# A transformer tower on one core: token ids and positions reach the one-hot comparisons through TensorE instead of DRAM

### What is the reference?

```
h = token_W[x] * (x != 0) + position(x)
h = h + attention0(layernorm(h))
h = h + routed_ffn(layernorm(h))
h = h + attention1(layernorm(h))
h = h + mixture_of_8_experts(layernorm(h))
```

### What was edited?

The two DRAM tensors, their writes and the 32 loads go. The pack's head now also holds an identity matrix, a selector sel (row 4s+t belongs to sequence s) and a mask mod (row 4s+t has a 1 in column t), and pe four times, shifted by 32 rows for each of four sequences (HOTS); the pack's pieces are issued right behind the head.

TensorE turns idn, a matmul with the identity, so that row 4s+t of a bank holds the ids of sequence s, slot t. VectorE multiplies this by the mask (blocks) to a matrix IDX of 128 x 512 that has one non-zero block in each row. A matmul of IDX with one selector column, repeated 128 times, spreads the ids of one sequence over 128 partitions in PSUM (spread_ids); the comparison reads them there. Positions go the same way (PDX), but one matmul with the selectors of four sequences, 32 partitions each, spreads four sequences at once (spread_pos), and one comparison makes OP for all four; the position product is then three matmuls with the table part whose rows belong to that member of the four.

The embedding is written out for all 32 sequences. It uses banks 6 and 7; the products use banks 0, 1 and 5 in two steps, after sequences 7 and 17; low_weights comes ahead of products. first_norms stands at sequences 24, 26, 28 and 30, and the first turn after embedding 28.

The core of the difference, with all that is named below:

```diff
-EARLY = 16
+EARLY = 8
+CENTRE, LOWER, FUSE, FUSED, NORM = 8, 15, 17, 20, 24
 CONSTS = 7
...
-HEAD = [("tok", D), ("pe", D), ("iota", 1), ("row", 1)]
+HEAD = [("tok", D), ("pe", HOTS * D), ("iota", 1), ("row", 1), ("ident", P), ("sel", NSEQ), ("mod", NT)]
...
-
-            sp.wait_ge(ids_ready, 1)
-            sp.dma_start(ids_dram.rearrange("s (p t) -> p s t", t=NT),
-                         idn[:, :].rearrange("p (s t) -> p s t", t=NT)).then_inc(ids_out, 16)
-            sp.wait_ge(pos_ready, 1)
-            sp.dma_start(pos_dram.rearrange("s (p t) -> p s t", t=NT),
-                         posn[:, :].rearrange("p (s t) -> p s t", t=NT)).then_inc(pos_out, 16)
-            sp.wait_ge(ids_out, 16)
-            sp.wait_ge(pos_out, 16)
...
-                sp.dma_start(idb[:, slot, :, :],
-                             ids_dram[rows, :].unsqueeze(0).to_broadcast([P, LOAD, SEQ])).then_inc(ids_in[slot], 16)
-                sp.dma_start(posb[:, slot, :, :],
-                             pos_dram[rows, :].unsqueeze(0).to_broadcast([ROWS, LOAD, SEQ])).then_inc(pos_in[slot], 16)
...
             step = -(-(width - n_head) // PIECES)
-            pieces = [(a, min(a + step, width)) for a in range(n_head, width, step)]
-            for k in range(NSEQ // LOAD):
-                load_ids(k)
-                if LOADS <= k + 1 < LOADS + PIECES:
-                    a, b = pieces[k + 1 - LOADS]
-                    sp.dma_start(W[:, a:b], pack[:, a:b]).then_inc(pack_in, 16)
+            for a in range(n_head, width, step):
+                b = min(a + step, width)
+                sp.dma_start(W[:, a:b], pack[:, a:b]).then_inc(pack_in, 16)
             sp.dma_start(route_sb[:, :], route).then_inc(route_in, 16)
...
-                sc_.activation(hb(i), bank[par][:, 0:NT * D].rearrange("p (t d) -> p t d", t=NT),
+                sc_.activation(hb(i), bank[6 + i % 2][:, 0:NT * D].rearrange("p (t d) -> p t d", t=NT),
                                ACT.Copy).then_inc(h0_ready, 1)
 
+            act.wait_ge(head_in, 16)
+            sc_.activation(IB[:, :], w("ident"), ACT.Copy).then_inc(early_set, 1)
+            sc_.activation(SELB[:, :], w("sel"), ACT.Copy).then_inc(early_set, 1)
+            sc_.activation(SELP[:, :, :], w("sel").unsqueeze(2).to_broadcast([P, NSEQ, NSEQ]),
+                           ACT.Copy).then_inc(early_set, 1)
...
                     evac_x(s, 0, 0)
+                    for i in range(NSEQ - 2, NSEQ):
+                        embed(i)
...
+            def blocks(dst, src):
+
+                return v.tensor_tensor(dst[:, :, :], src[:, 0:P].unsqueeze(1).to_broadcast([P, NT, P]),
+                                       over(w("mod"), P), ALU.mult)
...
             dve.wait_ge(tok_in, 16)
+            dve.wait_ge(head_in, 16)
             v.tensor_copy(idn[:, :], tk[:, :]).then_inc(ids_ready, 1)
...
+            dve.wait_ge(ids_turned, 1)
+            blocks(IDX, bank[0]).then_inc(idx_ready, 1)
...
-            dve.wait_ge(head_in, 16)
...
-            tables = W[:, a:a + 2 * D].rearrange("p (a d) -> p a d", a=2)
+            tables = W[:, a:a + (1 + HOTS) * D].rearrange("p (a d) -> p a d", a=1 + HOTS)
             link(v.tensor_copy(T3[:, :, 0, :], tables))
...
-            link(v.tensor_tensor(T3[:, :, 2, :], rest[:, :, :], T3[:, :, 1, :], ALU.subtract))
-            for k in range(PARTS):
-                rows = slice(k * NSEQ, (k + 1) * NSEQ)
-                v.tensor_copy(TP[rows, :], T3[rows, 1, k, :]).then_inc(parts_ready, 1)
+            v.tensor_tensor(T3[:, :, 2, :], rest[:, :, :], T3[:, :, 1, :], ALU.subtract).then_inc(parts_ready, 1)
 
             def one_hots(i):
...
+                if i % HOTS == 0:
+                    q = i // HOTS
+                    dve.wait_ge(pos_spread, q + 1)
+                    if q >= 2:
+                        dve.wait_ge(emb_ready, i - HOTS)
+                    v.tensor_scalar(OP[:, q % 2, :], bank[4][:, :], w("row"), None, ALU.is_equal).then_inc(op_ready, 1)
+                dve.wait_ge(ids_spread, i + 1)
                 if i >= HOTS:
                     dve.wait_ge(emb_ready, i - HOTS + 1)
-                v.tensor_scalar(OH[:, i % HOTS, :].rearrange("k (t p) -> k t p", t=NT),
-                                idb[:, at_[0], at_[1], :].rearrange("k (p t) -> k t p", t=NT),
-                                w("iota"), None, ALU.is_equal).then_inc(oh_ready, 1)
-                v.tensor_scalar(OP[:, i % HOTS, :].rearrange("k (t p) -> k t p", t=NT),
-                                posb[:, at_[0], at_[1], :].rearrange("k (p t) -> k t p", t=NT),
-                                w("row", ROWS), None, ALU.is_equal).then_inc(op_ready, 1)
+                v.tensor_scalar(OH[:, i % HOTS, :], bank[2 + i % 2][:, :], w("iota"), None,
+                                ALU.is_equal).then_inc(oh_ready, 1)
+
+            dve.wait_ge(pos_turned, 1)
+            blocks(PDX, bank[1]).then_inc(pdx_ready, 1)
...
             for i in range(NSEQ):
                 one_hots(i)
-                if i == EARLY + 2:
+                if i == CENTRE:
                     centre_weights()
-                if i == EARLY + 4:
+                if i == LOWER:
+                    low_weights()
+                if i == FUSED:
                     products()
-                if i == EARLY + HIGHS + 4:
-                    low_weights()
-                if i >= NSEQ - 4:
-                    first_norms(a0, i - (NSEQ - 4))
+                if NORM <= i < NORM + 8 and i % 2 == 0:
+                    first_norms(a0, (i - NORM) // 2)
...
-            pe.wait_ge(parts_ready, PARTS)
...
+            pe.wait_ge(early_set, 2)
+            pe.wait_ge(ids_ready, 1)
+            mm(bank[0][:, 0:P], idn[:, :], IB[:, :], start=True, stop=True).then_inc(ids_turned, 1)
+
+            def spread_ids(i):
+                if i >= 2:
+                    pe.wait_ge(oh_ready, i - 1)
+                mm(bank[2 + i % 2][:, :], SELB[:, i:i + 1].to_broadcast([P, P]),
+                   IDX[:, :, :].rearrange("k t p -> k (t p)"), start=True, stop=True).then_inc(ids_spread, 1)
+
+            def spread_pos(q):
+                if q >= 1:
+                    pe.wait_ge(op_ready, q)
+                else:
+                    pe.wait_ge(early_set, 3)
+                mm(bank[4][:, :], SELP[:, q * HOTS:(q + 1) * HOTS, :].rearrange("k s j -> k (s j)"),
+                   PDX[:, :, :].rearrange("k t p -> k (t p)"), start=True, stop=True).then_inc(pos_spread, 1)
+
+            pe.wait_ge(idx_ready, 1)
+            spread_ids(0)
+            spread_ids(1)
+            pe.wait_ge(pos_ready, 1)
+            mm(bank[1][:, 0:P], posn[:, :], IB[:, :], start=True, stop=True).then_inc(pos_turned, 1)
+            pe.wait_ge(pdx_ready, 1)
+            spread_pos(0)
+            pe.wait_ge(parts_ready, 1)
+
+            def embed(i):
+                q, member = i // HOTS, i % HOTS
...
                 for t in range(NT):
-                    o = bank[slot % 2][:, t * D:(t + 1) * D]
+                    o = bank[6 + i % 2][:, t * D:(t + 1) * D]
                     cols = slice(t * P, (t + 1) * P)
                     for k in range(PARTS):
-                        mm(o, OH[:, slot, cols], T3[:, 0, k, :], start=(k == 0), stop=False)
-                    last = mm(o, OP[:, slot, cols], TP[:, :], start=False, stop=True)
+                        mm(o, OH[:, member, cols], T3[:, 0, k, :], start=(k == 0), stop=False)
+                    for k in range(PARTS):
+                        last = mm(o, OP[:, q % 2, cols], T3[:, 1 + member, k, :], start=False, stop=(k == PARTS - 1))
                 last.then_inc(emb_ready, 1)
...
+                if i + 2 < NSEQ:
+                    spread_ids(i + 2)
+                if member == 0 and i + HOTS < NSEQ:
+                    spread_pos(q + 1)
+
+            def plain_products():
+                pe.wait_ge(pack_in, 16 * PIECES)
+                pe.wait_ge(idx_ready, 1)
+                pe.wait_ge(pdx_ready, 1)
+                a = at["wx"][0]
+                mm(bank[0][:, :], w("ct", D + 1), W[0:D + 1, a:a + SEQ], start=True, stop=True)
+                mm(bank[1][:, :], w("ct", D + 1), W[0:D + 1, a + SEQ:a + WIDE], start=True, stop=True)
+                mm(bank[5][:, 0:HID + NEXP1], w("ct", D + 1), W[0:D + 1, a + WIDE:a + WIDE + HID + NEXP1],
+                   start=True, stop=True).then_inc(prod_ready, 1)
+
+            def fused_products():
+                pe.wait_ge(centred, FIXED)
+                pe.wait_ge(high_set, HIGHS)
+                pe.wait_ge(low_set, LOWS)
+                mm(bank[0][:, 0:P], w("wq0", D), w("wk0", D), start=True, stop=True)
+                mm(bank[1][:, 0:P], w("wq1", D), w("wk1", D), start=True, stop=True)
+                mm(bank[5][:, 0:D + 1], w("wv", D + 1), w("wo1", D + 1), start=True, stop=True)\
+                    .then_inc(fused_ready, 1)
...
+            for i in range(NSEQ):
+                embed(i)
+                if i == EARLY - 1:
```

(6 more changed lines are left out.)

130 lines of the change are left out of this document (51 added, 79 removed).

### Where does the old version spend its time?

How to read it: one execution, slowest core, us unless ns; L and a number is a source line. 1 busy time by engine, 2 the same in 40 slices (tenths; PEclk the granted TensorE clock), 3 DMA queues, 4 the chain that set the end, 5 groups by cost and what they waited for, 6 DMA issues and landing times.

```text
span 1013.3 us, 20527 instructions
## 1 busy us (share of the span) xinstructions
PE 927.8 (92%) x5964; PEld 631.8 (62%) x5964; DVE 661.0 (65%) x1864; ACT 540.6 (53%) x1065; POOL 490.1 (48%) x779
## 2 busy tenths in 40 slices
PE   0579999999998888888999999999999999999998
PEld 0456666666666555555666666666667666666665
DVE  1686787878887888886888888886343343343431
ACT  0234555555555555553555555556555665565564
POOL 0036555454546888894454545554434434434410
PEclk9867999999999999998999999999999999999999
DMA  8930000000000221210000000000000000000000
GB/s 8 278 99 1 2 0 0 0 0 0 1 1 29 56 63 56 59 53 1 1 1 0 0 0 0 1 1 1 12 12 16 16 10 16 16 10 16 16 11 22
DMA packets 31309, 22.35 MB, mean 22 GB/s; under 512 B 14498, under 2 KB 26914, under 8 KB 31266
## 3 DMA queue, kind: packets, MB, share of 16 engines
q1 hardware_dynamic: 31266, 21.81, 9.4%
HBM read 17.54 MB, written 4.26 MB: 22 GB/s over the span
## 4 chain that ended last, share of the span: by engine, by line
PE 72%; DVE 11%; POOL 7%; issue 5%; DMA 4%; DVEq 0%; ACT 0%; SPq 0%; POOLq 0%
PE bank L1179 11%; PE bank L1005 7%; PE bank L1014 7%; PE bank L1159 7%; PE bank L1006 6%; DVE nmax L734 6%; PE bank L1160 6%; PE bank L980 6%; PE bank L927 5%; PE bank L993 4%; PE bank L952 3%; POOL stat L376 2%; PE bank L1169 2%; PE bank L969 2%; DMA pos<-posn 2%
## 5 line engine op out<-in xcount | busy, mean ns | idle before, releaser
L383 POOL TENSOR_TENSOR XN<-XC,stat 128x252 f32<-128x252 f32 x128 | 85.4, 667 | 215.4 <-PE bank L1014 210.4
L734 DVE TENSOR_REDUCE nmax<-bank 128x1 fp32r<-128x512 f32 x256 | 165.0, 686 | 34.6 <-PE bank L980 30.1
L376 POOL TENSOR_TENSOR stat<-stat,half 128x4 f32<-128x4 f32 x128 | 134.3, 1049 | 91.2 <-DVE stat L652 88.6
L512 ACT ACTIVATE PT<-bank 128x512 f32<-128x512 f32 x256 | 139.4, 595 | 46.4 <-PE bank L1006 46.4
L1014 PE MATMUL bank<-PT,XN 128*64 128x256 f32 x1024 | 138.3, 392 | 0.0
L561 ACT ACTIVATE PT<-bank 128x512 f32<-128x512 f32 x256 | 132.0, 605 | 11.2 <-PE bank L1160 11.2
L486 ACT ACTIVATE OT<-bank 128x256 f32<-128x256 f32 x96 | 36.8, 383 | 183.4 <-PE bank L1014 132.0
L1179 PE MATMUL bank<-PT,W 128*64 128x256 f32 x1024 | 122.8, 382 | 0.0
L464 ACT ACTIVATE X<-bank 128x512 fp32r<-128x512 f32 x128 | 76.4, 597 | 80.1 <-PE bank L927 80.1
L1005 PE MATMUL bank<-QH,X 128*128 128x512 f32 x256 | 116.5, 455 | 0.4 <-ACT Q L505 0.4
L1159 PE MATMUL bank<-X,WH 128*128 128x512 f32 x256 | 108.0, 422 | 0.8 <-ACT K L552 0.8
(11 more groups left out here) (124 smaller groups left out, 1656.6 us busy)
## 6 DMA issues: line engine op xcount, KB each, us to landing
WR<-experts SPq DMA_DIRECT2D x64, 129.0 KB, 2.1
PT<-ids SPq DMA_DIRECT2D x16, 256.0 KB, 5.3
out<-H SPq DMA_DIRECT2D x32, 128.0 KB, 1.7
posb<-pos SPq DMA_DIRECT2D x16, 192.0 KB, 5.7
W<-pack SPq DMA_DIRECT2D x5, 263.0 KB, 6.5
W<-pack SPq DMA_DIRECT2D x1, 262.5 KB, 8.6
W<-pack SPq DMA_DIRECT2D x1, 65.0 KB, 4.6
tk<-tokens SPq DMA_DIRECT2D x1, 64.0 KB, 4.4
```

What stands on the lines that cost most here:

```text
L376: pl.tensor_tensor(stat[:, par, 3, :], stat[:, par, 2, :], half[:, :], ALU.pow).then_inc(sigma_done, 1)
L512: sc_.activation(PT[:, par, kt, :], bank[4 + kt % 2][:, :], ACT.Exp, scale=SCALE).then_inc(s.e_ready, 1)
L734: v.tensor_reduce(nmax[:, par, t:t + 1], bank[2 + t % 2][:, :], axis=AX, op=ALU.max, negate=True).then_inc(s.max_ready, 1)
```

### How fast was the old version?

| | us |
|---|---|
| median of 3 runs (lowest to highest) | 1017.17 (1013.14 to 1017.37) |
| the profiled execution | 1015.07 |
| its span, first to last instruction | 1013.3 |
| TensorE busy in the span | 927.8 (92%) |
| VectorE busy | 661.0 (65%) |
| ScalarE busy | 540.6 (53%) |
| GpSimd busy | 490.1 (48%) |
| mean granted TensorE clock, share of 2.4 GHz | 0.978 |

### What happened to the run time?

The kernel now needs 1.5% less time.

| | before | after |
|---|---|---|
| median, us (lowest to highest, 4 runs each) | 1016.50 (1013.14 to 1017.37) | 1000.52 (1000.42 to 1001.37) |
| the profiled execution | 1015.07 | 1000.58 |
| its span | 1013.3 | 998.8 |
| M, the start of the first spread of maxima | 82.27 | 68.71 |
| first embedding matmul | 31.54 | 15.40 |

The changed kernel is faster: ratio 0.985, 95% interval 0.983 to 0.987. The forecast was 1002. Of the 14.5 us between the two profiled executions, 13.56 are M.

The account below looks back on a forecast made before the run. The prediction took the embedding's chain of waits up to M as the bound, the end moving with M. Its terms put M at 69.1, 13.2 earlier: 1015.07 - 13.2 = 1001.9, rounded 1002 us; range 996 to 1010.

Parts of the forecast that it names:

- The start: Before the first embedding matmul: head lands at 6.45 (bounds 5.8 to 7.7), matmul at 14.7 instead of 31.54 us.
- Steps (1) to (5): Embedding from 14.7 to 42.75 us: TensorE slow for 4.65 until 19.35, 17.5 sequences at 1.0, then products and holds.
- (3): Products on TensorE: 5.78 us at the slow level, half of it at the fast one, reaching 39.75.
- (4): Low weights on VectorE ahead of comparison 16 hold TensorE for 1.5 us, reaching 41.25.
- (5): Every fourth comparison, behind that of the positions, holds TensorE some 0.3 us, five times, reaching 42.75.
- Step (6): After comparison 20 VectorE is the bound: copies 2.0, comparisons 8.7, norms 6.1, hand-overs 1.0, GpSimd wait 1.3; sum 62.1.
- (7): Embedding 31 at TensorE's slow level: 1.5 us with its end, reaching 63.6.
- (8): From the end of embedding 31 to M: 8.1 us before, less 2.4 and 0.2, leaving 5.5; M at 69.1.
- Rival A: The slow TensorE clock comes back in part, from sequence 16 on: M 3 to 9 later, 1005 to 1011 us; chance 0.20.
- B: TensorE slow to the end of the embedding, mean 1.73 us a sequence: M at 85.5, 1018 us; chance 0.05.
- C: Holds are cheaper, comparisons at 0.40 us: 997, or 995 with no GpSimd wait and an earlier head; chance 0.13.
- D: GpSimd's norms set M anyway, so taking out DRAM wins less: M 7.6 later, 1009.5 us; chance 0.02.

Follow-up runs that it names:

- copied_ids: Changed kernel with squares 3 behind comparison 31, and ScalarE copying spread ids of sequences 20 to 31 to SBUF as bf16 for the comparison: 997.19 us.
- hold_clock: Changed kernel with 16 matmuls without a reader in TensorE's hole ahead of embedding 31: 999.47 us, ratio 0.981.
- three together: Changed kernel with squares 3 behind comparison 31, id work ahead of the wait for the head, and matmuls without a reader before 15 us: 992.09 us.

### Why was the prediction right, and where it was not?

- **The start.** The head landed at 6.95, not 6.4, within its bounds: 5.7 us after its issue where the sum had 5.2. (Its 249 KB are the 243.0 KB of the page in another unit, which changes the sum by less than 0.1.) The first embedding matmul came at 15.40, not 14.7. The rest of the path went as summed: 8.33 us from idn to it, where the sum had 8.25.
- **Steps (1) to (5).** The slow level lasted from 15.4 to 21.3, 5.9 us and not 4.65: TensorE had holes in it, where the earlier trace rows had none. With the later start that is some 1.2 us late, by the steps' own prices. The products cost what (3) had, 2.87 us (26.03 to 27.99 and 40.35 to 41.26) for 2.9. The holds of (4) and (5) were too dear: 3.0 in the sum, while TensorE was idle for 0.44 ahead of embedding 12 and 1.90 ahead of embedding 16, and for no more than about 0.1 anywhere else between 21.3 and embedding 19:

```profile
32.36 0.26 PE L917 MATMUL bank<-T,OH 128*128 128x64 bf16 x3 [0.44 <-DVE OH L626]
...
38.20 0.26 PE L917 MATMUL bank<-T,OH 128*128 128x64 bf16 x3 [1.90 <-DVE OH L626]
```

  So embedding 19 began at 42.18 and was done at about 43.0, against 42.75. The slow level was mis-sized one way and the holds the other, and that they nearly cancel is luck. One link was wrong as well: the sum has comparison 20 done just behind embedding 19, but comparison 20 waits for its spread (0.51 <-PE bank L887 in the rows above), which is written behind embedding 18. That it was done at 43.1, against 43, is no confirmation of the order in the sum.
- **Step (6).** Comparison 31 ended at 62.2 against 62.1, and squares 3 waited 1.40 against 1.3. Between comparisons 20 and 31 VectorE stands still for 0.53, 0.20 and this 1.40 only, so it is the bound there, as the step has it. What was taken from it arrived: 2.81 of 2.81 for sum 4, squares 3 and their wait, 1.53 of 1.6 for the copies, while 2.3 us more on TensorE cost 0.44. How far this goes is not shown; in copied_ids, with its longer round, VectorE was no longer the bound.
- **Steps (7) and (8).** Embedding 31 ran at the slow level but for its first matmuls, and 5.0 us lay between its end (63.34 and 0.35) and M where 5.5 were forecast. M was 68.71 against 69.1.
- **M carries to the end.** From the second spread of maxima to the end of the span it took 921.7 us before and 921.2 after, and 920.1 to 921.9 in all fourteen kernels. Between M and that spread it takes 7.26 to 7.28 us where the clock is up at M and stays up, 8.49 and 8.85 (hold_clock and the changed kernel) where it is up at M and falls behind it, and 9.34 to 9.92 where it is down at M. So the end moves with M, but not exactly: this is the 0.9 us beyond M that the change gained (0.49 of it here), and the 2.6 that three together lost.
- **The rivals.** Rival A fell: from 20 to 60 the clock read 1.00, and it was down only around embedding 31 and behind M, where steps (7) and (8) had it in part. B fell with it (its mean of 1.73 us is 1.72 by its own sum). The Trainium skill (TensorE: Matmul & The Clock Gate, A second HAM failure mode: psum-queue depth-cycling) has a kernel whose short gaps between groups made the clock go back and forth. That did not happen here up to 60 us: the window from 55 to 60 with TensorE busy 2.90 of 5.00 us still reads 1.00. From 62 to 73, around the first round of the attention, it did go down, up, down and up again. C's price of 0.40 did not occur. D fell: squares 0 to 2 did not wait for GpSimd, only squares 3 did, by the 1.40 of step (6).

### What carries over to other kernels?

Ask of each wait in an in-order engine what is queued behind it: 2.8 us of norms and their wait, ahead of one comparison, were worth all of 2.8, while 4.5 us of cheaper comparisons were worth 0.6, because the copy that made them cheap lengthened the round that each of them waits for. When a stage is made earlier, follow the marker into the next stage and look at the clock there: three edits moved M by 7.2 us, as summed, and in the profiled execution 1.0 of it was given back at once because TensorE was at its lower level just then. And undo the parts of a change one by one, and look at which of them belong together: the reordering that came with this one was worth nothing here, and half of it, the norms without the turn, put into the kernel before cost 5.7 us.
